# Graph attention in four layers: 12 loads an item instead of 16, one turn of the row maxima instead of two, and a new order of work in both attention stages

## The edit

The q operand's three copied blocks are loaded as two transfers that each repeat 8 rows twice, instead of three plain ones: 6 loads a buffer instead of 8 and 12 an item instead of 16. The order of the blocks changes from high, low, low, high to high, high, low, low. The maxima are turned by TensorE into rows 32 to 63 only (4 matmuls for 8 in `a`), ScalarE copies them once instead of twice, and GpSimd copies rows 32 to 63 to 64 to 95 (K). Both plans get new kinds and new orders. Kinds A, D, B in `a`: 10, 3, 13 before and 8, 6, 12 after; in `b`: 2, 10, 14 before and 2, 12, 12 after. In `b` all work of an item after the scoring now has lag 2 or less.

```diff
--- before.py
+++ after.py
@@ -347,7 +347,7 @@
 UNITS = 4
 PIECE = HALF // UNITS
 PRODUCTS = 4 * C
-SHIFTS = ((32, 64), (64, 96))
+SHIFT, SHIFT_TWIN = slice(32, 64), slice(64, 96)
 PRODUCT_ROWS = (0, 96)
 PAIRS = RT // 2
 LAGS = 3
@@ -397,35 +397,36 @@
 
 FULL = Plan(
     "a", first_row=0, rows=ROWS * (RT - 2), pieces=4, ring=18,
-    kinds="AABBABBBAADABBDDABBBABBABA",
+    kinds="BDABADBAABDABBBABBBDDABDAB",
     pe="""
-    U0:0 U1:0 Q0:2 Q1:2 A0:2 A1:2 P10:3 P11:3 Q2:2 U2:0 Q3:2 Q4:2 U3:0 A4:2 P12:3 Q5:2 Q6:2 U4:0 Q7:2 U5:0
-    Q8:2 A8:2 U6:0 Q9:2 Q10:2 A9:2 Q11:2 U7:0 A11:2 Q12:2 U8:0 P0:2 Q13:2 Q14:2 Q15:2 U9:0 P1:2 P2:2 Q16:2
-    Q17:2 U10:0 A16:2 P3:2 P4:2 U11:0 Q18:2 Q19:2 Q20:2 U12:0 A20:2 P5:2 S0:1 P6:2 U13:0 Q21:2 Q22:2 U14:0
-    P7:2 P8:2 Q23:2 U15:0 Q24:2 Q25:2 A23:2 A25:2 P9:2""",
+    U0:0 Q0:2 Q1:2 Q2:2 U1:0 P10:3 A2:2 P11:3 U2:0 Q3:2 Q4:2 Q5:2 A4:2 P12:3 U3:0 Q6:2 Q7:2 U4:0 A7:2 S0:1
+    Q8:2 U5:0 A8:2 Q9:2 U6:0 P0:2 Q10:2 Q11:2 Q12:2 U7:0 A11:2 P1:2 U8:0 Q13:2 Q14:2 Q15:2 U9:0 A15:2 P2:2
+    U10:0 Q16:2 Q17:2 U11:0 Q18:2 P3:2 Q19:2 U12:0 Q20:2 Q21:2 P4:2 P5:2 A21:2 U13:0 Q22:2 U14:0 P6:2 P7:2
+    Q23:2 U15:0 Q24:2 Q25:2 A24:2 P8:2 P9:2""",
     dve="""
-    G0:1 M0:0 M1:0 M2:0 M3:0 M4:0 M5:0 M6:0 D10:2 M7:0 M8:0 D14:2 D15:2 M9:0 M10:0 M11:0 M12:0 M13:0 M14:0
-    M15:0""",
+    G0:1 M0:0 D1:2 M1:0 M2:0 D5:2 M3:0 M4:0 M5:0 M6:0 D10:2 M7:0 M8:0 M9:0 M10:0 M11:0 D19:2 M12:0 D20:2
+    M13:0 M14:0 D23:2 M15:0""",
     act="""
-    E25:3 X21:3 X22:3 E0-1:2 X24:3 C2:2 C3:2 E4:2 O0:3 C5:2 C6-7:2 X2:2 E8:2 X3:2 E9:2 X5:2 E11:2 C12:2
-    X10:2 C13:2 X6-7:2 X14:2 X15:2 C17:2 E16:2 X12-13:2 C18:2 C19:2 E20:2 X17:2 T0:1 C21:2 C22:2 X18-19:2
-    C24:2 E23:2""",
+    X22-23:3 C0:2 X25:3 E2:2 X1:2 C3:2 E4:2 O0:3 X0:2 C6:2 E7:2 X3:2 T0:1 E8:2 C9:2 X5-6:2 C12:2 E11:2 X10:2
+    X9:2 C13:2 C14:2 E15:2 C16:2 C17:2 C18:2 X12-13:2 X14:2 X19:2 X16:2 E21:2 C22:2 X20:2 X17:2 X18:2 C25:2
+    E24:2""",
     pool="""
-    B24:3 V0:1 B2:2 B3:2 B5:2 B6-7:2 B12:2 B13:2 B17:2 B18:2 B19:2 B21:2 B22:2""")
+    B25:3 V0:1 B0:2 B3:2 B6:2 K0:1 B9:2 B12:2 B13:2 B14:2 B16:2 B17:2 B18:2 B22:2""")
 REST = Plan(
     "b", first_row=ROWS * (RT - 2), rows=N - ROWS * (RT - 2), pieces=2, ring=18,
-    kinds="DDBBDBBDBBBADBDBBDBBBDBDAD",
+    kinds="BDBBBDBBDBBDBDBBDDBDADDDDA",
     pe="""
-    Q0:2 Q1:2 U0:0 Q2:2 P10:3 P11:3 Q3:2 Q4:2 Q5:2 P12:3 Q6:2 Q7:2 Q8:2 U1:0 U2:0 Q9:2 Q10:2 Q11:2 A11:2
-    P0:2 Q12:2 Q13:2 Q14:2 U3:0 U4:0 Q15:2 Q16:2 P1:2 P2:2 P3:2 Q17:2 U5:0 Q18:2 Q19:2 P4:2 P5:2 Q20:2 Q21:2
-    U6:0 Q22:2 P6:2 Q23:2 U7:0 Q24:2 A24:2 S0:1 P7:2 Q25:2 P8:2 P9:2""",
+    Q0:2 Q1:2 U0:0 Q2:2 Q3:2 Q4:2 Q5:2 U1:0 Q6:2 Q7:2 Q8:2 U2:0 Q9:2 Q10:2 Q11:2 Q12:2 Q13:2 U3:0 Q14:2
+    Q15:2 Q16:2 P0:2 Q17:2 U4:0 Q18:2 P1:2 S0:1 Q19:2 U5:0 Q20:2 A20:2 P2:2 Q21:2 Q22:2 U6:0 P3:2 P4:2 P5:2
+    Q23:2 Q24:2 U7:0 Q25:2 A25:2 P6:2 P7:2 P8:2 P9:2 P10:2 P11:2 P12:2""",
     dve="""
-    G0:1 D0:2 D1:2 M0:0 D4:2 D7:2 M1:0 M2:0 D12:2 D14:2 M3:0 M4:0 D17:2 M5:0 D21:2 M6:0 D23:2 M7:0 D25:2""",
+    D1:2 M0:0 D5:2 M1:0 D8:2 M2:0 D11:2 D13:2 M3:0 D16:2 D17:2 M4:0 D19:2 M5:0 D21-22:2 M6:0 D23:2 D24:2
+    M7:0 G0:0""",
     act="""
-    X22-23:3 X25:3 C2:2 X0-1:2 C3:2 C5:2 O0:3 X4:2 C6:2 C8:2 X2-3:2 C9-10:2 E11:2 X5-6:2 C13:2 X7-8:2 X12:2
-    C15-16:2 X9-10:2 X13-14:2 C18:2 C19:2 X17:2 C20:2 X15-16:2 C22:2 X18:2 X19:2 E24:2 T0:1 X20-21:2""",
+    C0:2 C2:2 C3:2 C4:2 C6:2 C7:2 X0-1:2 C9:2 C10:2 X8:2 X2-3:2 C12:2 X4-5:2 C14:2 C15:2 X6-7:2 X16:2 C18:2
+    X17:2 T0:1 X9-10:2 E20:2 X11-12:2 X13-14:2 X15:2 X21-22:2 X18-19:2 E25:2 X23:2 X24:2 O0:2""",
     pool="""
-    V0:1 B2:2 B3:2 B5:2 B6:2 B8:2 B9-10:2 B13:2 B15-16:2 B18:2 B19:2 B20:2 B22:2""")
+    V0:1 B0:2 B2:2 B3:2 B4:2 B6:2 B7:2 B9:2 B10:2 B12:2 B14:2 B15:2 B18:2 K0:1""")
 
 
 def turn_adjacency(nc, sem, plan, adj, adj_split, adj_turned):
@@ -681,13 +682,14 @@
         scored, unit_done, max_ready = sem(f"{tag}_scored"), sem(f"{tag}_unit_done"), sem(f"{tag}_max_ready")
         shift_split, shift_turned, shift_taken = sem(f"{tag}_shift_split"), sem(f"{tag}_shift_turned"), sem(f"{tag}_shift_taken")
 
+        shift_doubled = sem(f"{tag}_shift_doubled")
         turned = {"A": sem(f"{tag}_added_pe"), "D": sem(f"{tag}_turned_dve"), "B": sem(f"{tag}_turned_act")}
         freed = {"A": sem(f"{tag}_raised_psum"), "D": sem(f"{tag}_added_dve"), "B": sem(f"{tag}_copied_act")}
         added_pool, raised = sem(f"{tag}_added_pool"), sem(f"{tag}_raised")
         multiplied, acc_taken = sem(f"{tag}_multiplied"), sem(f"{tag}_acc_taken")
         passed_dve, passed_pool, passed_sp = sem(f"{tag}_passed_dve"), sem(f"{tag}_passed_pool"), sem(f"{tag}_passed_sp")
 
-        QK_LOADS = 16 * 8
+        QK_LOADS = 16 * 6
         SPLITS = 4
         EACH = {kind: TILE_KINDS.count(kind) for kind in "ADB"}
         MOVES = {kind: [w for w in sorted(moved_as) if TILE_KINDS[w] == kind] for kind in "ADB"}
@@ -775,17 +777,19 @@
         @block.sync
         def _(sp):
             sp.wait_ge(padded, 15)
-            q_rows, k_rows = (planes.rearrange("s c n -> (s c) n") for planes in (q_planes, k_planes))
+            k_rows = k_planes.rearrange("s c n -> (s c) n")
 
             def load_qk(k_buf, q_buf, done, head, chunk):
 
                 for side, base in enumerate(PRODUCT_ROWS):
-                    sp.dma_start(k_buf[base:base + 32, :].bitcast(fp32),
+                    sp.dma_start(k_buf[base:base + PRODUCTS, :].bitcast(fp32),
                                  k_rows[:, bass.ds(head * N + side * HALF, HALF)].unsqueeze(0)
-                                 .broadcast_to([2, 16, HALF])).then_inc(done, 16)
-                    for at, a, n in ((0, 0, 16), (16, 8, 8), (24, 0, 8)):
-                        sp.dma_start(q_buf[base + at:base + at + n, :].bitcast(fp32),
-                                     q_rows[a:a + n, bass.ds(head * N + (chunk * CROWS + plan.first_row), CROWS)]).then_inc(done, 16)
+                                 .broadcast_to([2, 2 * C, HALF])).then_inc(done, 16)
+                    for part in range(2):
+                        at = base + part * 2 * C
+                        sp.dma_start(q_buf[at:at + 2 * C, :].bitcast(fp32),
+                                     q_planes[part, :, bass.ds(head * N + (chunk * CROWS + plan.first_row), CROWS)]
+                                     .unsqueeze(0).broadcast_to([2, C, CROWS])).then_inc(done, 16)
 
             def load_for_max(item, p, head, chunk):
 
@@ -932,6 +936,34 @@
                 pool.tensor_tensor(parts[:, :, 2], left[0:ROWS, :], parts[:, :, 1], ALU.subtract) \
                     .then_inc(shift_split, 1)
 
+            def double_shift(item, p, t, at):
+
+                done = issued_before(t, at)
+                for counted in done:
+                    pool.wait_ge(*counted)
+                    pool.sem_inc(passed_pool, 1)
+                pool.wait_ge(shift_taken, item + 1)
+                pool.sem_inc(passed_pool, 1)
+                pool.tensor_copy(q_op[p][SHIFT_TWIN, :], q_op[p][SHIFT, :]).then_inc(shift_doubled, 1)
+                pool.wait_ge(shift_doubled, item + 1)
+                pool.sem_inc(passed_pool, 1)
+
+            def issued_before(t, at):
+
+                found = {}
+                for back in range(LAGS + 2):
+                    for kind, i, lag in reversed(plan.pool[:at] if back == 0 else plan.pool):
+                        name = "add" if kind == "B" else "split"
+                        if kind == "K" or name in found or not reached(t, back, lag):
+                            continue
+                        item = t - (back + lag)
+                        found[name] = added_until(item, i) if kind == "B" else (shift_split, item * SPLITS + SPLITS)
+                return list(found.values())
+
+            def reached(t, back, lag):
+
+                return not isinstance(t, int) or 0 <= t - back - lag < STEPS
+
             def add_beside(item, w):
 
                 tiles = moved_as[w]
@@ -940,12 +972,19 @@
                 pool.tensor_tensor(ring_of(tiles), ring_of(tiles), adj_of(tiles), ALU.add).then_inc(added_pool, 1)
 
             def body(t, p, chunk, local):
-                for kind, i, item, deep, lag in planned(plan.pool, t, p):
+                at = -1
+                for kind, i, lag in plan.pool:
+                    at += 1
+                    if isinstance(t, int) and not 0 <= t - lag < STEPS:
+                        continue
+                    item, deep = t - lag, (p - lag) % 2
                     if kind == "B":
                         for w in moved_as[i] if opens_chunk(local, lag) else []:
                             pool.wait_ge(adj_t_loaded[w], chunk * 16 + 16)
                             pool.sem_inc(passed_pool, 1)
                         add_beside(item, i)
+                    elif kind == "K":
+                        double_shift(item, deep, t, at)
                     else:
                         split(item, deep)
 
@@ -974,12 +1013,14 @@
```

(20 more changed lines are left out.)

## What the kernel has to compute

```python
n, d = x.shape                              # 3327, 128
h = Wq.shape[0] // d                        # 8
q = (x @ Wq.T).reshape(d, n, h)
k = (x @ Wk.T).reshape(d, n, h)
v = (x @ Wv.T).reshape(d, n, h)
a = jnp.einsum('dnh,dmh->dnm', q, k) * d ** (-0.5)
a = a + adj + adj
a = jax.nn.softmax(a, axis=2)
out = jnp.einsum('dnm,dmh->dnh', a, v).reshape(n, h * d) @ Wo.T
x = layernorm(x + out)
...
```

## The kernel as it stood

| | |
|---|---|
| time, median of 3 runs | 22525.88 us (22517.17 to 22533.28) |
| the profiled execution's own time, and its span | 22537.06 us, 22535.4 us |
| TensorE matmul, VectorE, ScalarE, GpSimd busy | 87%, 74%, 84%, 65% of the span |
| mean granted TensorE clock | 0.922 |
| matmuls that add adj in `a` (kind A), line 1003 | x30720, 2796.9 us busy |
| the page's slices (563 us each) that are `a` | about 2 to 30 of 40: TensorE and ScalarE at 9 tenths or more |
| slices that are `b` | about 31 to 34: TensorE 7, ScalarE 7, VectorE 6, GpSimd 5 tenths, clock 7 tenths |

### Profiler output for the unedited kernel

How to read it: one execution, slowest core, us unless ns; L and a number is a source line. 1 busy time by engine, 2 the same in 40 slices (tenths; PEclk the granted TensorE clock), 3 DMA queues, 4 the chain that set the end, 5 groups by cost and what they waited for, 6 DMA issues and landing times. The chain is left out here.

```text
span 22535.4 us, 707661 instructions
## 1 busy us (share of the span) xinstructions
PE 19611.4 (87%) x195280; PEld 9429.7 (42%) x195280; DVE 16696.7 (74%) x32974; ACT 18875.7 (84%) x34148; POOL 14542.6 (65%) x14546
## 2 busy tenths in 40 slices
PE   4499999999999999999999999999997777766844
PEld 1344443444434444344444444344443444446714
DVE  1488887888878888788888888788885666674182
ACT  1499999999999999999999999999996777553342
POOL 1288887888878888788877888788885555400000
PEclk6799999999999999999999999999998777788967
DMA  6611112111121111211122111211111111312433
GB/s 174 217 61 61 61 61 83 61 61 62 61 82 62 61 61 61 83 61 61 61 77 67 61 61 62 83 61 62 61 61 58 64 64 64 102 67 100 149 130 112
DMA packets 902473, 1761.41 MB, mean 78 GB/s; under 512 B 182713, under 2 KB 642176, under 8 KB 868960
## 3 DMA queue, kind: packets, MB, share of 16 engines
q1 hardware_dynamic: 898487, 1714.23, 23.9%
q0 software_dynamic: 3744, 44.28, 0.6%
HBM read 1545.38 MB, written 212.41 MB: 78 GB/s over the span
## 5 line engine op out<-in xcount | busy, mean ns | idle before, releaser
L940 POOL TENSOR_TENSOR a_probs_t<-a_probs_t,a_adj_f 128x512 f32<-128x512 f32 (+2 forms) x9216 | 12435.1, 1376 | 2740.9 <-ACT a_probs_t L1129 2695.3
L1077 DVE CUSTOM_DVE_ANT_1 a_unused<-a_score,a_adj 128x832 bf16<-128x832 f32 x12288 | 12024.5, 1020 | 2629.0 <-PE a_score L970 2608.4
L1137 ACT ACTIVATE a_probs_t<-a_probs_t 128x512 f32<-128x512 f32 (+2 forms) x9984 | 7542.9, 798 | 0.4 <-POOL a_probs_t L940 0.3
L992 PE MATMUL a_turn<-a_q,a_k 64*128 64x512 f32 (+1 forms) x19968 | 6338.2, 463 | 252.9 <-DMA a_q<-q_planes 82.9
L970 PE MATMUL a_score<-a_k_max,a_q_max 64*128 64x416 f32 x24576 | 5796.8, 399 | 251.6 <-DMA a_q_max<-q_planes 146.1
L1129 ACT ACTIVATE a_probs_t<-a_turn 128x512 f32<-128x512 f32 (+2 forms) x9216 | 5855.4, 690 | 42.0 <-PE a_turn L992 22.4
L1021 PE MATMUL a_acc<-a_probs_t,a_v 128*9 128x256 f32 x79872 | 5631.9, 381 | 2.5 <-ACT a_probs_t L1137 1.6
L1122 ACT ACTIVATE a_probs_t<-a_turn 128x512 f32<-128x512 f32 (+1 forms) x6912 | 4759.8, 703 | 229.7 <-PE a_turn L1003 202.5
L992 PEld LDWEIGHTS a_turn<-a_q,a_k 64*128 64x128 f32 (+1 forms) x19968 | 2807.5, 184 | 3450.1 <-issue 1092.3
L970 PEld LDWEIGHTS a_score<-a_k_max,a_q_max 64*128 64x128 f32 x24576 | 2472.1, 185 | 1692.5 <-issue 847.7
L1003 PE MATMUL a_turn<-a_adj_t,a_thrice_b 128*32 128x512 bf16 x30720 | 2796.9, 389 | 42.2 <-DMA a_adj_t<-a_adj_split 42.2
(11 more groups left out here) (277 smaller groups left out, 12316.8 us busy)
## 6 DMA issues: line engine op xcount, KB each, us to landing
a_k_max<-k_planes SPq DMA_DIRECT2D x1536, 208.0 KB
a_k<-k_planes SPq DMA_DIRECT2D x1536, 208.0 KB
a_v<-v_tiles SPq DMA_DIRECT2D x768, 117.0 KB
hop_rows_in<-in_adj_dram SPq DMA_DIRECT2D x50, 1663.5 KB
b_k_max<-k_planes SPq DMA_DIRECT2D x256, 208.0 KB
b_k<-k_planes SPq DMA_DIRECT2D x256, 208.0 KB
a_q_max<-q_planes SPq DMA_DIRECT2D x1536, 32.0 KB
a_q_max<-q_planes SPq DMA_DIRECT2D x3072, 16.0 KB
```

Source lines behind the costliest of these rows:

```text
L940: pool.tensor_tensor(ring_of(tiles), ring_of(tiles), adj_of(tiles), ALU.add).then_inc(added_pool, 1)
L992: mm = pe.matmul(turn[0:n, SLOTS.index(("Q", w)) % TURNS, 0:CROWS], k_op[p][rows, i * 128:i * 128 + n], q_op[p][rows, :], start=True, stop ...
L1077: dve.tensor_tensor_reduce(out=unused[0:ROWS, k % 2], in0=score[k % 2][0:ROWS, :, 0:PIECE], in1=adj_rows[0:ROWS, j].rearrange("q (s n) -> ...
L1137: act.activation(ring_of(tiles), ring_of(tiles), ACT.Exp, scale=2.0).then_inc(raised, 1)
```

## A guess before measuring

The prediction took ScalarE to bound `a` and the wait for q's load to bound `b`. It summed 22526 - 397 (`b`) - 253 (`a`) - 10 (adjacency) to about 21865 us, range 21600 to 22180.

## Timing with the edit

New time over old: 1.0553, so slower.

The changed kernel takes 23770.44 us, median of 4 runs (23763.75 to 23787.01), against 22529.58 us for the kernel before: ratio 1.0553, 95% interval 1.0537 to 1.0568. The prediction, 21865 us, had the wrong sign.

What follows compares the result with a forecast made beforehand.

Steps and rivals of the forecast that it cites:

- four fewer transfers shorten `b`'s loop: In `b`, four fewer transfers at about 0.59 us each shorten the load loop by at least 2.4 us an item.
- `b`'s new order: In `b`, the new order with four fewer transfers takes an item from 17.4 to 14.3 us, saving 397 us.
- the 14 us that I had put under the wait: In `b`, below the load wait lie TensorE's 13.1 us and VectorE's 11.4 plus two adds; 14.3 taken.
- `a`'s work: In `a`, ScalarE saves 0.77 us an item; 0.33 is left after losses, so 253 us are saved.
- took off more than half of it for VectorE: In `a`, three more adds bring VectorE to 19.5 of 20.0 us, delaying scores and slots; a good half lost.
- the 10 forecast: Laying out the adjacency changes by some 10 us, counted as a saving.
- The strongest way to slower: VectorE's adds hold `a` at 21.5 us an item (+540), `b` saves only 190: 22,875 us; slower has chance 0.05.

## Looking back

### Why the prediction was wrong

**The main cause of the loss is the way q is loaded, and it is shown both ways.** The kernel before with only the new q transfers took 23651 us (+5.0%), and the changed kernel with only its q transfers put back took 21933 us (-2.6%). The new transfers repeat q's rows twice with the repeat as the outermost dimension. That puts q on two of the 16 DMA engines, and as k is loaded so already, an item of `a` waits for those two: 22.0 us in the steady stretch, where the same kernel with the old q loads needs 19.95. The new transfers cost 1124 us with the old order and 1838 us with the new. All else in the change together is worth 594 us when q is loaded the old way.

**The step that failed: that four fewer transfers shorten `b`'s loop.** The prediction read `b`'s wait for q as a queue that is short of issue time, priced a transfer at 0.59 us, took four off (2.4 us) and with the new order forecast 397 us saved; `b` took 243 us longer. It counted transfers, named their landing only as a possible further gain, and never asked which engines move their bytes. So the sum has no DMA term in `a` either, where 253 us were to be saved and 1025 were added. But the profile before had the answer. `b` moves 832 KB of k an item, 16.1 us at 53 GB/s on two engines, and its item was 17.4 us; fewer than two packets were in flight for only 0.1% of its time. In `a` the windows showed 0.13 and 53 GB/s, then nothing, and the DMA lay idle for 2.0 us of an item's 20.8. So the two engines had some slack in `a` and none in `b`. q's 256 KB on the same engines take 4.9 us (128 KB and half of that in `b`), less the little that these two had carried of q before. So `b` went to 19.3 and `a`, that had seemed bound by ScalarE alone, to 22.4 us an item. Nor is issue cheaper: the trace shows three plain q loads issued in 1.2 us and two repeated ones in 1.4 to 1.5:

```profile
2006.79 1.21 SPq L787 DMA_DIRECT2D a_q_max<-q_planes  x3
...
2020.68 1.48 SPq L790 DMA_DIRECT2D a_q_max<-q_planes  x2
```

**`b`'s new order: forecast worth a good part of 397 us, measured nothing.** With the q loads of before, `b` took 2221 us in the new order and 2228 in the old. A stage that waits for its loads doesn't gain from a better order. With the new q loads in both orders it took 2471 and 2469. Nor does loading k and q with 8 outermost give the 14 us that I had put under the wait: at 16.9 us an item the sync engine issues without a break, 16 loads at 0.69 us. That limit belongs to those loads, each of which takes longer to issue than a plain q load (0.28 to 0.37 us). The kernel before issued all transfers of an item in 12.2 us and then waited, so issue was not what held its `b` at 17.4.

**`a`'s work: the sum was right, the deduction wrong.** ScalarE's saving was summed as 0.77 us an item, from one tile, one shift copy and one instruction. With q loaded the old way ScalarE is 997.55 us busy of 1000 over 50.1 items, 19.9 us an item where it was 20.6: 0.7 saved, and all of it came through, 16193 to 15625 us for the stage. The prediction took off more than half of it for VectorE, which would be close to full. It was at 967.56 us of 1000, 19.3 us an item, and its wait for the scores fell from 149.3 to 12.6 us in 1000: work filled gaps that were there. No wait of TensorE for the GpSimd copy (605 ns) stands in the list for the same 1000 us, and the 12 us less ahead of `a`, where the adjacency is laid out, are near the 10 forecast.

**The strongest way to slower, as named, was wrong too.** It had VectorE's adds hold up the scores in `a` at 21.5 us an item and `b` still gaining 190 us. With the old q loads the same adds ran at 19.95 us an item, and `b` got slower instead: the time rose for another reason. Neither range nor rivals held a DMA limit: 0.92 on faster was far too sure for a change that rewrites the access patterns of every load of q.

**What stays open.** With the new transfers the new order is 120 us slower than the old one, though both wait for the same loads (22.0 and 21.8 us an item in the steady stretch of `a`). In the old order TensorE's wait for q was spread (46 waits in 1000 us, longest 1.1 us) and the granted clock stayed at 1.00. In the new one it came in 33 waits of up to 2.5 us, and the clock averaged 0.96: after a wait of 2.3 us the window rows show 0.90 and then 0.50, that is 1.2 GHz, for some 3 us. That fits the sign, but no run isolates it. The steady rate of `a` is the same with k on 2 or 8 engines (802 and 803 units in 1000 us), yet the stage took 133 us less with 8. The traces show where: the 16 items around each of the five turns to a new chunk took 50 to 51 us more than 16 steady ones with k on 2 engines, and 17 to 31 us more with k on 8. Adj for the next chunk is loaded there too, but what in the turn is slow was not tried. And no run puts q alone on 8 engines with k left on two.

### What to carry to other kernels

Fewer, cleverer transfers are not cheaper ones: before you let a transfer repeat rows, look at which dimension is outermost, since a repeat of 2 there put the whole load on 2 of 16 DMA engines, and with 8 rows outermost for q and k alike the same bytes gave the fastest variant. A low mean DMA share is no sign of slack: here 0.13 all the time was two engines at their limit, and one-microsecond windows tell a share that is steady from one that comes and goes. An engine can end at 97% in its stage without costing time, as VectorE did, if its idle time was waiting for the engine that the same change relieves; sum the work, but don't take off a loss that no wait in the trace shows.

### What the runs showed of the hardware

- A load of 32 rows with a repeat of 2 outermost moves at 53 GB/s with a DMA share of 0.13, two packets in flight; a packet of 6,656 bytes took a median of 253 ns there and 295 ns with 8 outermost.
- Issuing one load took the sync engine 0.28 us for a plain q load of 8 rows, 0.37 us for one of 16 and 0.63 to 0.74 us for one that is repeated or permuted.
- Issue itself got slower with the new q loads: four stores of sums took 1.7 us to issue in the kernel before and 3.2 to 3.4 us in the changed kernel, and single q loads up to 2.7 us. A busy DMA alone does not do it: in `b` of the kernel before, where two engines never rested either, four stores took 1.7 to 1.8 us. What does is not shown.
- In the item that was looked at, TensorE's granted clock fell from 1.00 to 0.50 about when work resumed after 2.3 us of idleness and stayed there for some 3 us; waits of at most 1.1 us, once an item, in the kernel before with the new q loads left it at 1.00.
